# Heavy attention: the second half of each pass is issued after the scores of the next pass

**Profiler page.** The page is one execution under the profiler, slowest core; times in us unless marked ns, Lnnn a source line. Parts: engine busy times, 40 slices in busy tenths (PEclk is TensorE's granted clock), DMA queues, the critical chain, the costliest instruction groups (busy, mean ns, idle before and its releaser), DMA issues.

```text
span 8503.6 us, 71805 instructions; the slowest of 8 cores (8408.0 to 8503.6 us)
## 1 busy us (share of the span) xinstructions
PE 5567.6 (65%) x22320; PEld 2093.8 (25%) x22320; DVE 3293.9 (39%) x5992; ACT 1409.0 (17%) x1824; POOL 305.9 (4%) x337
## 2 busy tenths in 40 slices
PE   5231233255554555541898888988889889898897
PEld 1010000123333333210332332323323233233232
DVE  2755444574444444324332333323323233233332
ACT  1012100002222222111111111111111111111111
POOL 0012100000000000000000000000000000000000
PEclk8565555575555555675987999989999888889988
DMA  2110000100000000102121112021111201111110
GB/s 92 45 10 0 0 0 0 45 10 1 1 1 1 1 1 1 50 0 31 16 31 16 31 16 31 16 31 16 31 16 31 31 16 31 16 21 26 18 29 40
DMA packets 149718, 169.25 MB, mean 20 GB/s; under 512 B 56132, under 2 KB 125268, under 8 KB 142948
## 3 DMA queue, kind: packets, MB, share of 16 engines
q0 software_dynamic: 140688, 111.63, 9.0%
q1 hardware_dynamic: 8660, 53.04, 1.8%
HBM read 267.68 MB, written 8.39 MB: 32 GB/s over the span
## 4 chain that ended last, share of the span: by engine, by line
PE 45%; DVE 4%; issue 2%; ACT 1%; DMA 1%; POOL 0%; DVEq 0%; ACTq 0%; PEldq 0%; POOLq 0%
PE pSIM L1422 23%; PE pSIM L1496 13%; PE pSIM L1427 4%; PE pMISC L1383 2%; PE pMISC L1464 2%; DVE x L1519 2%; PE pSIM L1502 1%; ACT gtmp L1446 1%; DVE gTq L1457 1%; DVE gtmp L1451 1%; DMA b3ce<-b3c 1%; DVE u2sb L1475 0%; PE pSIM L1405 0%; DVE u3sb L1401 0%; DVE u1sb L1396 0%
## 5 line engine op out<-in xcount | busy, mean ns | idle before, releaser
L1496 PE MATMUL pSIM<-gTq,w2b 128*128 128x512 bf16 x4096 | 1226.5, 448 | 302.0 <-DVE gTq L1457 225.2
L1422 PE MATMUL pSIM<-xl2T,w1b 128*128 128x512 bf16 x4096 | 1012.9, 392 | 21.9 <-DVE u3sb L1401 21.9
L1519 DVE SCALAR_TENSOR_TENSOR x<-pSIM,x 128x512 f32<-128x512 f32 x1024 | 707.8, 691 | 798.0 <-PE pSIM L1496 455.4
L1422 PE MATMUL pSIM<-xl2T,w3b 128*128 128x512 bf16 x4096 | 998.6, 388 | 0.0
L1451 DVE TENSOR_TENSOR gtmp<-gtmp,gtmp 128x512 bf16<-128x512 bf16 x512 | 217.5, 425 | 1916.4 <-ACT gtmp L1446 1916.4
L1437 ACT ACTIVATE gtmp<-pSIM,b1ce 128x512 bf16<-128x512 f32 x512 | 351.8, 687 | 2992.1 <-PE pSIM L1427 2966.1
L1050 PE MATMUL pT<-idbf,attnbf 128*128 128x128 bf16 x2048 | 259.1, 307 | 594.9 <-ACT attnbf L1034 569.8
L1496 PEld LDWEIGHTS pSIM<-gTq,w2b 128*128 128x128 bf16 x4096 | 387.8, 108 | 1055.6 <-issue 895.8
L1422 PEld LDWEIGHTS pSIM<-xl2T,w1b 128*128 128x128 bf16 x4096 | 366.5, 99 | 530.2 <-issue 220.2
L1422 PEld LDWEIGHTS pSIM<-xl2T,w3b 128*128 128x128 bf16 x4096 | 363.2, 99 | 498.0 <-issue 183.4
L1446 ACT ACTIVATE gtmp<-pSIM,b3ce 128x512 bf16<-128x512 f32 x512 | 351.8, 687 | 745.5 <-PE pSIM L1427 745.5
(11 more groups left out here) (265 smaller groups left out, 4677.3 us busy)
## 6 DMA issues: line engine op xcount, KB each, us to landing
w1b<-w1q POOLq DMA_DIRECT2D x32, 1024.0 KB, 10.3
w3b<-w3q POOLq DMA_DIRECT2D x32, 1024.0 KB, 14.3
w2b<-w2q POOLq DMA_DIRECT2D x32, 1024.0 KB, 17.1
xs<-xT SPq DMA_DIRECT2D x24, 1024.0 KB, 4.9
xc<-xT SPq DMA_DIRECT2D x16, 1024.0 KB, 5.4
out<-x SPq DMA_DIRECT2D x8, 1024.0 KB, 10.2
wst<-wqkv POOLq DMA_DIRECT2D x8, 256.0 KB, 4.4
cos<-cos SPq DMA_DIRECT2D x1, 1024.0 KB
```

Source lines behind the costliest of these rows:

```text
L1422: E.matmul(pSIM[:, 512 * bank:512 * bank + 512], wb[:, 512 * dc + 128 * hc:512 * dc + 128 * hc + 128], xl2T[:, 2048 * dc + 512 * tc: 2048 ...
L1496: ins = E.matmul(pch(yb), w2b[par][:, 1024 * hc + 128 * dc: 1024 * hc + 128 * dc + 128], gTq[:, 512 * hc:512 * hc + 512], start=(hc == 0), ...
L1519: E.scalar_tensor_tensor(x1[:, 2048 * dc + 512 * tc: 2048 * dc + 512 * tc + 512], pch(yb), 1.0, x1[:, 2048 * dc + 512 * tc: 2048 * dc + 51 ...
```

**Timings so far.**

| what | us |
|---|---|
| median of 2 runs (8434.79 to 8526.75) | 8480.77 |
| the profiled execution's own time | 8505.12 |
| its span (slowest core) | 8503.6 |
| first score matmul of the loop starts at | 1870.0 |
| last multiply of the loop (L1120) starts at | 3526.6 |
| TensorE busy, whole span | 5567.6 (65%) |
| VectorE busy, whole span | 3293.9 (39%) |
| ScalarE busy, whole span | 1409.0 (17%) |

**Computes.**

```python
k = jnp.concatenate([nk, k], axis=2)
v = jnp.concatenate([nv, v], axis=2)
sim = jnp.einsum('bhid,bhjd->bhij', q, k) * dh ** (-0.5)
attn = jax.nn.softmax(sim, axis=-1)
out = jnp.einsum('bhij,bhjd->bhid', attn, v)
```

**Patch.** The instructions of a pass behind the exponential are kept in lists (`tailT` for TensorE, `tailV` for VectorE) and put into the engines' lists one pass later: on TensorE behind the next pass's scores, on VectorE behind the next pass's maximum. The head's end (`headend`) comes one pass later too; it broadcasts in eight pieces of 256 columns in place of four of 512, and the null column of the scores moves to column 384 of `pMISC`, outside those 256. The eviction on ScalarE stays behind the exponentials of its own pass.

```diff
+    tailT, tailV, tailH = [], [], [None]
     for it in range(128):
...
         P.do("tensor", (lambda qsl=qsl, hp=hp, hr=hr: lambda E:
-                        E.matmul(pMISC[:, 0:1], qsl,
+                        E.matmul(pMISC[:, 384:385], qsl,
...
              waits=[(S["ex"], B["ex"] + max(0, 3 * it)), (S["rb"], S["rb"].n)],
              inc=S["sim"])
+        for th in tailT:
+            th()
+        tailT = []
         for kc in range(4):
             P.do("vector", (lambda kc=kc: lambda E:
                             E.reduce_max(smwk[:, 2 + kc:3 + kc],
...
                         E.reduce_max(smwk[:, sl:sl + 1], smwk[:, 2:7], axis=AX.X,
                                      negate=True))(),
              inc=S["mx"], drain=True)
+        for th in tailV:
+            th()
+        tailV = []
+        if tailH[0] is not None:
+            tailH[0]()
+            tailH[0] = None
+        oeW = S["oe"].n
...
+        P.do("scalar", lambda E: E.copy(attnT[:, 0:1024], pT[:, 0:1024]),
+             waits=[(S["tp"], B["tp"] + 3 * it + 1)], inc=S["tes"], drain=True)
...
-        P.do("tensor", tpb(0, 0), waits=[(S["ex"], B["ex"] + 3 * it + 1),
-                                         (S["tes"], B["tes"] + it),
-                                         (S["tev"], B["tev"] + 2 * it)],
-             inc=S["tp"])
...
+        tailT = [
+            (lambda it=it: P.do("tensor", tpb(0, 0),
+                 waits=[(S["ex"], B["ex"] + 3 * it + 1),
+                        (S["tes"], B["tes"] + it),
+                        (S["tev"], B["tev"] + 2 * it)], inc=S["tp"])),
+            (lambda it=it: P.do("tensor", tpb(8, 1),
+                 waits=[(S["ex"], B["ex"] + 3 * it + 2),
+                        (S["tev"], B["tev"] + max(0, 2 * it - 1))], inc=S["tp"])),
+            (lambda it=it: P.do("tensor", (lambda: lambda E:
+                 E.transpose(pT[0:1, 0:128], attnbf[:, 2048:2049], idbf[:, :]))(),
+                 waits=[(S["ex"], B["ex"] + 3 * it + 3),
+                        (S["tes"], B["tes"] + it + 1)], inc=S["tp"])),
+            (lambda it=it, oeW=oeW: P.do("tensor", av(0, 8, start=True),
+                 waits=[(S["oe"], oeW), (S["tes"], B["tes"] + it + 1)])),
+            (lambda it=it: P.do("tensor", av(8, 16),
+                 waits=[(S["tev"], B["tev"] + 2 * it + 1)])),
...
+        tailV = [
+            (lambda it=it: P.do("vector", lambda E:
+                 E.tensor_copy(attnT[:, 1024:2048], pT[:, 1024:2048]),
+                 waits=[(S["tp"], B["tp"] + 3 * it + 2)], inc=S["tev"], drain=True)),
...
         if qc == 15:
...
-            for tcq in range(4):
...
+            def headend(h=h, hr=hr, hp=hp, it=it):
...
+                for tcq in range(8):
+                    P.do("tensor", (lambda tcq=tcq: lambda E:
+                                    E.matmul(pMISC[0:128, 0:256], ones_f[0:1, :],
+                                             denrow[0:1, 256 * tcq:256 * tcq + 256],
+                                             start=True, stop=True))(),
+                         waits=[(S["rr"], S["rr"].n), (S["rb"], S["rb"].n),
+                                (S["ex"], min(B["ex"] + 3 * (it + 1) + 3,
+                                              B["ex"] + 3 * 128)),
+                                (S["mx"], min(B["mx"] + it + 2,
+                                              B["mx"] + 128))],
+                         inc=S["mm3"])
...
+            tailH[0] = headend
+    for th in tailT:
+        th()
+    for th in tailV:
+        th()
+    if tailH[0] is not None:
+        tailH[0]()
```

More of the change, by code:

```diff
@@ L1026, in build @@
                  drain=True)
-        P.do("vector", lambda E: E.tensor_copy(smwk[:, 6:7], pMISC[:, 0:1]),
+        P.do("vector", lambda E: E.tensor_copy(smwk[:, 6:7], pMISC[:, 384:385]),
              waits=[(S["sim"], B["sim"] + 5 * it + 5)], drain=True)
@@ L1042, in build @@
         P.do("scalar", (lambda sl=it % 2: lambda E:
-                        E.activation(attnbf[:, 2048:2049], pMISC[:, 0:1], AF.Exp,
+                        E.activation(attnbf[:, 2048:2049], pMISC[:, 384:385], AF.Exp,
                                      bias=smwk[:, sl:sl + 1], scale=1.0))(),
              inc=S["ex"], drain=True)
+        P.do("scalar", lambda E: E.copy(attnT[:, 0:1024], pT[:, 0:1024]),
+             waits=[(S["tp"], B["tp"] + 3 * it + 1)], inc=S["tes"], drain=True)
         def tpb(j0, half):
@@ L1054, in tpb, with av @@
             return f
-        P.do("tensor", tpb(0, 0), waits=[(S["ex"], B["ex"] + 3 * it + 1),
-                                         (S["tes"], B["tes"] + it),
-                                         (S["tev"], B["tev"] + 2 * it)],
-             inc=S["tp"])
[L1059 to L1072, removed]
+        def av(j0, j1, h=h, start=False):
             def f(E):
@@ L1081, in av @@
             return f
[L1082 to L1100, removed]
@@ L1101, in build @@
-        if qc == 15:
[L1102 to L1107, removed]
-            for tcq in range(4):
[L1109 to L1125, removed]
@@ new lines, in build @@
+        tailT = [
[14 more added lines that the diff above has]
+                 waits=[(S["tev"], B["tev"] + 2 * it + 1)])),
+            (lambda it=it, h=h: P.do("tensor", (lambda h=h: lambda E:
+                 E.matmul(pOUT[0:65, 0:128],
+                          hv[0:1, 520 * 16 + 65 * h:520 * 16 + 65 * h + 65],
+                          attnT[0:1, 2048:2176], start=False, stop=True))(),
+                 waits=[(S["tev"], B["tev"] + 2 * it + 2)], inc=S["av"])),
+        ]
@@ new lines, in build @@
+        tailV = [
+            (lambda it=it: P.do("vector", lambda E:
+                 E.tensor_copy(attnT[:, 1024:2048], pT[:, 1024:2048]),
+                 waits=[(S["tp"], B["tp"] + 3 * it + 2)], inc=S["tev"], drain=True)),
+            (lambda it=it: P.do("vector", lambda E:
+                 E.tensor_copy(attnT[0:1, 2048:2176], pT[0:1, 0:128]),
+                 waits=[(S["tp"], B["tp"] + 3 * it + 3)], inc=S["tev"], drain=True)),
+            (lambda it=it, qc=qc: P.do("vector", (lambda qc=qc: lambda E:
+                 E.tensor_copy(denrow[0:1, 128 * qc:128 * qc + 128],
+                               pOUT[64:65, 0:128]))(),
+                 waits=[(S["av"], B["av"] + it + 1)], drain=True)),
+            (lambda it=it, hr=hr, hp=hp, qc=qc: P.do("vector",
+                 (lambda hr=hr, hp=hp, qc=qc: lambda E:
+                  E.tensor_copy(heavyT[64 * hr:64 * hr + 64,
+                                       2048 * hp + 128 * qc:
+                                       2048 * hp + 128 * qc + 128],
+                                pOUT[0:64, 0:128]))(),
+                 inc=S["oe"], drain=True)),
+        ]
@@ new lines, in build @@
+        if qc == 15:
+            def headend(h=h, hr=hr, hp=hp, it=it):
+                P.do("vector", lambda E: E.reciprocal(denrow[0:1, :],
+                                                      denrow[0:1, :]), drain=True)
+                P.do("vector", (lambda: lambda E:
+                                E.tensor_tensor(denrow[0:1, :], denrow[0:1, :],
+                                                selqbf32[0:1, :], ALU.mult))(),
+                     inc=S["rr"], drain=True)
+                for tcq in range(8):
[9 more added lines that the diff above has]
+                         inc=S["mm3"])
+                    P.do("vector", (lambda tcq=tcq: lambda E:
+                                    E.tensor_copy(rbig[:, 256 * tcq:256 * tcq + 256],
+                                                  pMISC[0:128, 0:256]))(),
+                         waits=[(S["mm3"], S["mm3"].n)], inc=S["rb"], drain=True)
+                P.do("vector", (lambda hr=hr, hp=hp: lambda E:
+                                E.tensor_mul(heavyT[64 * hr:64 * hr + 64,
+                                                    2048 * hp:2048 * hp + 2048],
+                                             heavyT[64 * hr:64 * hr + 64,
+                                                    2048 * hp:2048 * hp + 2048],
+                                             rbig[64 * hr:64 * hr + 64, :]))(),
+                     inc=S["oe"], drain=True)
+            tailH[0] = headend
```

**After the run.** New time over old: 0.9376, so faster.

| | before | after |
|---|---|---|
| median, us | 8473.87 (10 runs, 8434.22 to 8545.86) | 7992.57 (11 runs, 7920.62 to 8156.07) |
| profiled execution, its span, us | 8503.6 | 7962.9 |
| loop, first score matmul to the end of the last head's multiply, us | 1870.0 to 3528.9: 1658.9 | 1881.0 to 3025.2: 1144.2 |
| span without the loop, us | 6844.7 | 6818.7 |

The ratio is 0.9376, with a 95% interval of 0.9331 to 0.9421; it compares only executions in which no die ran at a lower granted clock than the other, while the medians hold all of them. The loop gives 1658.9 - 1144.2 = 514.7 us. That is the change: the remaining 26 us of the two spans lie in stages that were not edited, and on core 0 the rest of the program took 6748 us before and 6768 us after.

A forecast was written before the change was run, and what follows sets the result against it. A chain visiting the engines in turn bounded each 11.03 us pass; after the change TensorE's own floor would, at 6.3 us. 8481 - 605 (128 passes) + 9 (head ends) = 7885 us, range 7780 to 8010.

The forecast's parts named there:

- the overlap that makes the gain: Heavy-attention loop: next pass's scores issued early, so VectorE reduces them while TensorE and ScalarE finish this pass; 605 us saved.
- The size of the pass: Heavy-attention loop: a pass falls from 11.03 to 6.3 us, near TensorE's floor; 4.73 us saved, times 128 is 605 us.
- 0.6 us of waits: TensorE in each new pass: estimated waiting for the second exponential and for the 1.01 us eviction ahead of the last transpose.
- TensorE's 5.73 us: Heavy-attention loop: TensorE's busy time per pass at the low clock, scaled from 155.92 us busy in a 300 us stretch.
- A higher clock: Heavy-attention loop: a fuller TensorE might get a higher clock and shorten the pass further, until VectorE limits; no size given.
- The head's end: Eight head ends: four round trips become eight shorter ones, about 12.2 us a head becoming 13.3, 9 us more in all.
- The sum: Whole kernel: 8481 us less 605 for the loop's passes plus 9 for the head ends, giving 7885 us.
- The way to the other side: Loop: TensorE and VectorE queues wait on each other, pass stays 11.03 us, kernel 8490 us; chance of within 2% 0.03.

**Why the prediction was right, and which term of it was mis-sized.**

The direction, the overlap that makes the gain, and the range were right: 7885 us was predicted (7780 to 8010), 7992.57 us is the median. Which engine limits the new pass was not right, and the range held with 17 us to spare. The main cause of the outcome is that a pass of the heavy loop fell from 11.09 to 6.85 us, because VectorE takes the next pass's maximum while TensorE transposes and multiplies this pass's weights. The loop went from 1658.9 to 1144.2 us with nearly the same busy time on every engine (VectorE 745.00 and 750.06 us). With VectorE's order put back alone, TensorE's new order kept, a pass took 12.85 us and the whole kernel was slower than before, ratio 1.0265 (1.0127 to 1.0403): the gain hangs on what VectorE does during the transposes, not on early scores as such. The early scores are still needed, since VectorE cannot take a maximum of scores that TensorE issues only behind the products.

- **The size of the pass.** This is the term that was mis-sized. The prediction took 6.3 us, TensorE's own busy time plus 0.6 us of waits, and gave VectorE about the same wait; it measured 6.85 us in the mean, 0.55 x 128 = 70 us more, or 63 us in the saving, since the pass before was 11.09 us and not 11.03. The wrong step is which engine limits. VectorE's pass, in most passes, is 3.08 + 2 x 0.16 + 0.69 + 0.21 + 2 x 0.28 = 4.86 us of instructions, 1.28 us of waiting for the second half's products, which themselves wait for VectorE's eviction, and about 0.1 us between any two of its instructions, 0.63 us in all: 6.77 us. The prediction left out the gaps and took half the wait.
- **That VectorE and not TensorE limits** was shown by taking as many matmuls, seven a pass, out of TensorE's queue at two places. Left out of the first half of the products, ahead of VectorE's wait, they changed nothing (loop 1145.7 us, against 1144.2); left out of the second half, inside that wait, they saved 82 us (1062.6 us), of which a pass at the unchanged low clock accounts for 78. With VectorE's reductions cut by 1.0 us the pass fell to 6.44 us at the low clock and then waited for the transposes: TensorE's limit is only 0.33 us below VectorE's 6.77 us.
- **TensorE's 5.73 us were misread.** The stretch of 300 us that they were scaled from was called one without a head end, and it held one: a reciprocal of 12.94 us on VectorE stands in it. In 99.3 us of the same trace with nine passes and no head end TensorE is busy 53.92 us, 5.99 us a pass. With the 0.6 us of waits that is 6.6 us; the limit of TensorE's order, measured with VectorE's reductions shortened, is 6.44.
- **A higher clock** was named as a further gain. It did not come: the granted clock of the loop was 0.51 before and after.
- **The head's end** was forecast to cost 9 us more in all and cost 28: from 30.0 to 33.5 us, eight times. The eight rounds were taken at 13.3 us and measured 8 x 1.93 = 15.4 us, against 4 x 3.05 = 12.2 us of the larger ones. Half the columns do not make half a round: TensorE's part of a broadcast went from 2.04 to 1.19 us, the copy from 0.69 to 0.42 us, and each round has one hand-over to VectorE and one back.
- **The sum.** 605 - 9 = 596 us were forecast; 543 - 28 = 515 came in the loop. The 81 us between are 63 us of the pass and 19 us of the head ends (rounded). Taken off the median before, the loop's 515 us give 7959 us, and the profiled execution took 7964.45; the median after lies 33 us above 7959, for which the loop does not account.
- **The way to the other side**, both queues waiting for each other in turn and the pass left at 11.03 us, did not come with this order. A wrong order is near, though: with TensorE's part moved and VectorE's not, a pass took 12.85 us.

**What to carry to other kernels.**

When a loop goes around several engines and none is full, issue the next pass's first part ahead of this pass's second part on every engine that takes part, and then add up each engine's queue with its gaps and with the waits for work that its own results release; the longest of these sums is the new pass, not the largest busy time. Before a stretch is divided by its passes, look for the rare instruction in it. To learn which queue limits, take the same work out at two places of one queue: if only one place pays, it is the wait around that place that counts.

**What the runs showed of the hardware that was not expected.**

The granted clock did not follow how full TensorE was. In 60.91 us of the loop after, nine passes without a head end, TensorE is busy 55.04 us; before, 53.92 us of 99.3. The windows view of these two stretches, after and before:

```profile
2180.59:2241.50 60.91, 55.04 (x351) 35.74 (x349) 40.56 (x89) 31.27 (x35) 0.00 (x0) 0.50 0.00 1
```

```profile
2302.00:2401.30 99.30, 53.92 (x351) 35.67 (x351) 40.98 (x90) 31.26 (x37) 0.00 (x0) 0.53 0.00 1
```

Both are the lower level, 1.2 GHz, almost throughout. In the expert stage, from 3800 to 5800 us of the kernel after, TensorE is busy 1752.08 of 2000 us and the clock is 0.90, mostly the upper level. The Trainium skill, page "TensorE: Matmul & The Clock Gate", section "What's actually happening", gives a busy array the 2.4 GHz. If busy is what the profile counts as busy, the loop after should by that have run at 2.4 GHz; the trace does not agree. With two of VectorE's four reductions cut to 32 columns, the same TensorE work in shorter passes, the clock over the loop was 0.57. What decides it here was not tried and stays open.

Eighteen passes of the kernel after, on core 5, take 6.97 to 7.14 us in place of 6.77. In one of 7.03 us VectorE's eviction starts 0.37 us after the maximum, not 0.10, with the same instructions ahead of it. All eighteen, by their number in the loop, are as long on core 7 and in the kernel with seven first-half products left out, so the place in the program matters; no run here says why.

In-order queues were plain to see. The Trainium skill, page "PSUM — Partial Sum Buffer", section "Engine vs sequencer instructions", says that VectorE's queue is strictly first in, first out and that matmuls start in program order. The trace agrees for VectorE: an unchanged set of VectorE instructions, taken in another order, moved the pass from 6.77 to 12.85 us.
